# Router logits computed with the router's weights stationary instead of the tokens

**Profiler page.** One profiled execution on the slowest core, in us unless ns is written; L12 is line 12 of the kernel. 1 busy time (PEld: TensorE's weight loads), 2 busy tenths in 40 slices (PEclk: granted clock), 3 DMA queues, 4 the chain that ended last, 5 costly groups with the idle time before them and its releaser, 6 DMA issues.

```text
span 248.8 us, 4662 instructions; the slowest of 8 cores (243.4 to 248.8 us)
## 1 busy us (share of the span) xinstructions
PE 231.9 (93%) x1788; PEld 208.4 (84%) x1788; DVE 163.8 (66%) x452; ACT 122.6 (49%) x252; POOL 60.7 (24%) x102
## 2 busy tenths in 40 slices
PE   4897989989979989999999999999999999999994
PEld 1767979969958778998988879989888788999994
DVE  6047998936727876779984457799544566456752
ACT  2034866886556764354576862555666312132200
POOL 7020215003412750052026620620165202000000
PEclk9999998999999999999999999999999999999999
DMA  6999405002080000000123000001230000100001
GB/s 140 306 303 331 162 2 143 22 0 56 23 248 31 0 3 1 3 0 0 42 68 94 4 0 4 0 0 43 69 96 0 3 0 0 44 0 0 3 0 40
DMA packets 7542, 14.19 MB, mean 57 GB/s; under 512 B 1484, under 2 KB 5600, under 8 KB 7392
## 3 DMA queue, kind: packets, MB, share of 16 engines
q1 hardware_dynamic: 7008, 12.89, 16.8%
q0 software_dynamic: 512, 1.00, 1.7%
HBM read 8.89 MB, written 1.00 MB: 40 GB/s over the span
## 4 chain that ended last, share of the span: by engine, by line
PE 74%; DVE 11%; ACT 8%; issue 3%; DMA 3%; POOL 1%; POOLq 0%; DVEq 0%; ACTq 0%
PE ps L502 68%; PE ps L506 4%; DMA once<-in_first 3%; ACT wide L1015 2%; PE ps L785 1%; ACT qt_up L1006 1%; ACT qt L1006 1%; DVE o L1366 1%; DVE rms L1438 1%; DVE rms L1418 1%; ACT wf L1006 1%; DVE wf L1641 1%; ACT probs L1035 1%; DVE stats L1383 1%; POOL rstd L1265 1%
## 5 line engine op out<-in xcount | busy, mean ns | idle before, releaser
L502 PE MATMUL ps<-xt,wf 128*128 128x326 f32 (+1 forms) x480 | 81.1, 325 | 1.7 <-DVE ht L1347 0.7
L502 PEld LDWEIGHTS ps<-xt,wf 128*128 128x128 f32 (+1 forms) x480 | 68.9, 188 | 7.8 <-issue 3.8
L502 PE MATMUL ps<-w_down_s,ht 128*128 128x192 f32 (+1 forms) x288 | 50.1, 328 | 1.2 <-DVE o L1366 1.2
L502 PEld LDWEIGHTS ps<-w_down_s,ht 128*128 128x128 f32 (+1 forms) x288 | 44.2, 174 | 4.0 <-DVE o L1366 1.9
L1340 DVE SCALAR_TENSOR_TENSOR once<-once,ps 128x326 f32<-128x326 f32 x48 | 23.6, 492 | 30.6 <-ACT once L1023 30.4
L1035 ACT ACTIVATE probs<-ps 128x792 f32<-128x792 f32 (+1 forms) x48 | 31.5, 668 | 19.6 <-PE ps L502 19.2
L1023 ACT ACTIVATE once<-ps 128x326 f32<-128x326 f32 x48 | 21.3, 443 | 26.1 <-PE ps L502 25.9
L1347 DVE TENSOR_TENSOR ht<-once,ps 128x326 f32<-128x326 f32 x48 | 23.8, 495 | 1.6
L1257 POOL TENSOR_TENSOR probs<-probs,const 128x512 f32<-128x512 f32 x16 | 19.4, 1211 | 11.4 <-ACT probs L1035 11.4
L1015 ACT ACTIVATE wide<-h,rstd 128x192 f32<-128x192 f32 (+1 forms) x30 | 14.5, 521 | 11.5 <-POOL rstd L1269 11.5
L1366 DVE SCALAR_TENSOR_TENSOR o<-ps,route,o 128x192 f32<-128x192 f32 (+1 forms) x36 | 13.1, 408 | 7.2 <-PE ps L502 7.2
(11 more groups left out here) (129 smaller groups left out, 370.5 us busy)
## 6 DMA issues: line engine op xcount, KB each, us to landing
ht<-in_w_ffn SPq DMA_DIRECT2D x2, 768.0 KB, 10.6
raw_apart<-in_w_ffn SPq DMA_DIRECT2D x2, 768.0 KB, 14.2
kt<-kt SPq DMA_DIRECT2D x16, 81.5 KB, 2.0
probs<-in_x_cols SPq DMA_DIRECT2D x2, 591.0 KB, 9.3
once<-in_first SPq DMA_DIRECT2D x2, 583.5 KB, 7.1
w_down_s<-in_w_down SPq DMA_DIRECT2D x1, 1152.0 KB, 7.7
probs<-in_w_rows SPq DMA_DIRECT2D x1, 772.0 KB, 8.1
out<-o SPq DMA_DIRECT2D x4, 192.0 KB
```

What stands on the lines that cost most here:

```text
L502: return nc.tensor.matmul(dst, lhs, rhs, start=first, stop=last)
```

**Starting point.**

| | before |
|---|---|
| median of 3 runs | 250.29 us (248.91 to 250.36) |
| the profiled execution's own time | 250.64 us |
| its span on the slowest core | 248.8 us (cores: 243.4 to 248.8) |
| granted TensorE clock, mean of each core | 0.991 to 1.000 |
| TensorE products / weight loads busy | 231.9 us (93%) / 208.4 us (84%) |
| VectorE, ScalarE, GpSimd busy | 163.8, 122.6, 60.7 us (66%, 49%, 24%) |
| chain that ended last, by engine | PE 74%, DVE 11%, ACT 8%, issue 3%, DMA 3% |
| router products, weight loads of them | 48, 191 ns median each |

**Reference program.**

```python
routing_probs = jax.nn.sigmoid(x @ router_w + routing_bias)      # x: tokens x 192, router_w: 192 x 3
scores, indices = jax.lax.top_k(routing_probs, K)                # K = 2 of 3 experts
scores = scores / scores.sum(axis=-1, keepdims=True)
combine_w = (jax.nn.one_hot(indices, E, dtype=x.dtype) * scores[..., None]).sum(axis=-2)
g = jnp.einsum('bsh,ehi->ebsi', x, routed_gate)
u = jnp.einsum('bsh,ehi->ebsi', x, routed_up)
h = jax.nn.silu(g) * u
out_e = jnp.einsum('ebsi,eih->ebsh', h, routed_down)
combined = jnp.einsum('ebsh,bse->bsh', out_e, combine_w)
return shared_out + combined
```

**Patch.** Before, each token tile was the stationary operand and the router's 4 or 8 columns moved: four products for each of three tiles, with token rows as the result. After, the router's weights are stationary and all 326 token columns move: four products, whose result has the logits' 8 rows (3 experts and a spare column, high part and low part) over token columns. ScalarE copies these from PSUM to SBUF, and three transposes bring them to token rows in another bank. VectorE then adds the two parts by a reduction and adds the bias in one instruction. The transposes stand behind the third value group, or one unit later in the last turn; the exp on ScalarE moves behind the third value copy, or two units later in the last turn. TensorE's wait for the biased logits ahead of the transposes of y is gone.

```diff
--- before.py
+++ after.py
@@ -101,6 +101,8 @@
 KEEP_BANK = [0, 1, 6, 7, 0, 1]
 TURNS_AT = [(0, 1), (2,), ()]
 XT_BANK, YT_BANK, EMBED_BANK, ROUTER_BANK, PROJ_BANK = 6, 2, 2, 1, 4
+ROUTE_ROWS_BANK, LONE_ROUTE_ROWS_BANK = 3, 0
+LOGIT_ROWS = 2 * R_COLS
 SPLIT_PARTS = len(SPLIT_AT) - 1
 START_EMBED_BANK, START_XT_BANK, START_YT_BANK = [EMBED_BANK, 4, 5, 3], [XT_BANK, 4], 0
 START_QKV_BANK = [QKV_BANK, [0, 4, 2]]
@@ -253,6 +255,7 @@
         unit_done = signal("unit_done", UNITS)
         down_done = signal("down_done", SUMS)
         router_done = signal("router_done", 1)
+        logits_turned = signal("logits_turned", 1)
 
 
         n1_applied = signal("n1_applied", 1)
@@ -268,6 +271,7 @@
         n2_applied = signal("n2_applied", 1)
         xt2_hi = signal("xt2_hi", 2)
         route_exp = signal("route_exp", 1)
+        logits_kept = signal("logits_kept", 1)
         tanh_done = signal("tanh_done", UNITS)
 
 
@@ -299,7 +303,7 @@
         xt2_lo = signal("xt2_lo", 2)
         route_biased = signal("route_biased", 1)
         route_seen = signal("route_seen", 1)
-        route_low = signal("route_low_added", 1)
+        route_summed = signal("route_summed", 1)
         gate_used = signal("gate_used", UNITS)
         h_ready = signal("h_ready", UNITS)
         summed = signal("summed", SUMS)
@@ -330,6 +334,8 @@
         def q_halves(b):
 
             return (qt[:], qt_up[:])
+
+        logits = rotated[:].rearrange("p a b -> p (a b)")[:, 0:COLS]
 
         def split_part(t, high):
 
@@ -805,12 +811,19 @@
             def router(b):
 
                 both = wr[:, 0:2, :].rearrange("p w c -> p (w c)")
+                mm(ps[0:LOGIT_ROWS, ROUTER_BANK, 0:COLS], both, xt2[:, 0, :], True, False)
+                for w, x in ((0, 1), (2, 2), (2, 3)):
+                    last = mm(ps[0:R_COLS, ROUTER_BANK, 0:COLS], wr[:, w, :], xt2[:, x, :], False, x == 3)
+                last.then_inc(router_done.sem, 1)
+
+
+            def logits_to_rows(b, A):
+
+                pe.wait_ge(logits_kept.sem, logits_kept.at(b, 1))
                 for t in range(TILES):
-                    at, out_rows = 2 * t * R_COLS, ps[0:TILE_COLS[t], ROUTER_BANK]
-                    mm(out_rows[:, at:at + 2 * R_COLS], xt2[:, 0, tile_cols(t)], both, True, False)
-                    for w, x in ((0, 1), (2, 2), (2, 3)):
-                        last = mm(out_rows[:, at:at + R_COLS], xt2[:, x, tile_cols(t)], wr[:, w, :], False, x == 3)
-                last.then_inc(router_done.sem, 1)
+                    last = turned(ps[0:TILE_COLS[t], ROUTE_ROWS_BANK if A else LONE_ROUTE_ROWS_BANK,
+                                     t * LOGIT_ROWS:(t + 1) * LOGIT_ROWS], logits[0:LOGIT_ROWS, tile_cols(t)], LOGIT_ROWS)
+                last.then_inc(logits_turned.sem, 1)
 
 
             def down(e, t, b, L=True, A=True):
@@ -843,6 +856,8 @@
                             score(m, b2, F and m % 2 == 0)
                     if not A and k == LONE_ROUTER_UNIT:
                         router(b3)
+                    if not A and k == LONE_ROUTER_UNIT + 1:
+                        logits_to_rows(b3, A)
                 if A:
                     for g in range(1 if i == 1 else 0, GROUPS):
                         if g == 2:
@@ -850,8 +865,8 @@
                             router(b3)
                         value(g, b2, F)
                 if A:
+                    logits_to_rows(b3, A)
                     down(0, 0, b3)
-                    pe.wait_ge(route_biased.sem, route_biased.at(b3, 1))
                     y_to_rows(b2)
                     if L:
                         norm1_turn(b1, F)
@@ -1070,6 +1085,12 @@
                 copy(y_cols[:, g, :], ps[:, bank, 0:COLS]).then_inc(y_kept.sem, 1)
 
 
+            def keep_logits(b):
+
+                act.wait_ge(router_done.sem, router_done.at(b, 1))
+                copy(logits[0:LOGIT_ROWS], ps[0:LOGIT_ROWS, ROUTER_BANK, 0:COLS]).then_inc(logits_kept.sem, 1)
+
+
             def route_power(b):
 
                 act.wait_ge(route_biased.sem, route_biased.at(b, 1))
@@ -1093,6 +1114,8 @@
                     if i == 1 and k in SPLIT_BEHIND:
                         ffn_high(SPLIT_BEHIND[k])
                     if not A and k == LONE_ROUTER_UNIT:
+                        keep_logits(b3)
+                    if not A and k == LONE_ROUTER_UNIT + 2:
                         route_power(b3)
                     if L and k >= 6:
                         t = (k - 6) // 2
@@ -1107,8 +1130,9 @@
                 if A:
                     for g in range(1 if i == 1 else 0, GROUPS):
                         if g == 2:
-                            route_power(b3)
+                            keep_logits(b3)
                         keep_y(g, b2, VALUE_BANK[g])
+                    route_power(b3)
                 if L:
                     for h in range(2):
                         keep_high(h, xt[:, 2 * h, :], XT_BANK + h, n1_turned, b1, xt_hi)
@@ -1495,18 +1519,17 @@
                 v.tensor_tensor(h1[:, 2], ps[:, PROJ_BANK + 1, 0:DIM], h0[:, b, 2], ALU.add).then_inc(h1_ready.sem, 1)
 
 
-            def route_bias(b):
-
-                dve.wait_ge(router_done.sem, router_done.at(b, 1))
-                z, z_low = (shaped(ps[:], [[2 * R_COLS, TILES - 1], [1, EXPERTS]], ROUTER_BANK * 512 + low * R_COLS)
-                            for low in range(2))
-                z2, z2_low = (ps[0:COLS2, ROUTER_BANK, at:at + EXPERTS]
-                              for at in (2 * (TILES - 1) * R_COLS, (2 * TILES - 1) * R_COLS))
-                v.tensor_tensor(route[:, 0, 0:TILES - 1], z_low, shaped(router_bias[:], [[0, TILES - 1], [1, EXPERTS]]), ALU.add)
-                v.tensor_tensor(route[0:COLS2, 0, TILES - 1], z2_low, router_bias[0:COLS2], ALU.add).then_inc(route_low.sem, 1)
-                dve.wait_ge(route_low.sem, route_low.at(b, 1))
-                v.tensor_tensor(route[:, 0, 0:TILES - 1], z, route[:, 0, 0:TILES - 1], ALU.add)
-                v.tensor_tensor(route[0:COLS2, 0, TILES - 1], z2, route[0:COLS2, 0, TILES - 1], ALU.add).then_inc(route_biased.sem, 1)
+            def route_bias(b, A):
+
+                dve.wait_ge(logits_turned.sem, logits_turned.at(b, 1))
+                bank = ROUTE_ROWS_BANK if A else LONE_ROUTE_ROWS_BANK
+                parts = shaped(ps[:], [[LOGIT_ROWS, TILES - 1], [1, EXPERTS], [R_COLS, 2]], bank * 512)
+                parts2 = shaped(ps[0:COLS2], [[1, EXPERTS], [R_COLS, 2]], bank * 512 + (TILES - 1) * LOGIT_ROWS)
+                v.tensor_reduce(route[:, 1, 0:TILES - 1], parts, AX_X, ALU.add)
+                v.tensor_reduce(route[0:COLS2, 1, TILES - 1], parts2, AX_X, ALU.add).then_inc(route_summed.sem, 1)
+                dve.wait_ge(route_summed.sem, route_summed.at(b, 1))
+                bias = shaped(router_bias[:], [[0, TILES], [1, EXPERTS]])
+                v.tensor_tensor(route[:, 0], route[:, 1], bias, ALU.add).then_inc(route_biased.sem, 1)
 
 
             def route_sum(b):
@@ -1565,15 +1588,15 @@
                             keep_k(g, b2, KEEP_BANK)
                     if i == 1 and k in SPLIT_BEHIND:
                         split_ffn(SPLIT_BEHIND[k])
-                    if k == LONE_ROUTER_UNIT and not A:
-                        route_bias(b3)
+                    if k == LONE_ROUTER_UNIT + 1 and not A:
+                        route_bias(b3, A)
                     if k == 1 and L:
                         dve.wait_ge(s_txt[b1], 64)
                         dve.wait_ge(h0_ready.sem, h0_ready.at(b1, 2))
                         moments(h0[:, b1], stats, stats_chain, b1, rstd, mean_var, n1_moments)
                 if F:
                     if A:
-                        route_bias(b3)
+                        route_bias(b3, A)
                     route_sum(b3)
                     for n in range(3):
                         route_pick(n, b3)
```

**Predicted.** TensorE, 93% busy, was taken to bound the kernel: 1.23 - 0.60 - 0.35 = 0.28 us gained per image, 1.1 us over four images, about 0.5%. Likeliest 249.1 us, from 247.8 to 250.5 in 8 cases of 10.

**After the run.** The edit hardly moved the run time (-0.43%).

| | before | after |
|---|---|---|
| median | 249.98 us | 248.92 us |
| ratio, with its 95% interval | | 0.9957 (0.9940 to 0.9974) |
| span of the profiled execution, slowest core | 248.8 us | 247.7 us |
| TensorE products / weight loads busy | 231.9 / 208.4 us | 230.1 / 204.9 us |
| VectorE, ScalarE busy | 163.8, 122.6 us | 163.6, 124.0 us |

The change makes the kernel 0.43% faster, which is 0.0043 x 250 = 1.1 us (0.65 to 1.5).

The account below looks back on a forecast made before the run.

Parts of the forecast that it names:

- 0.28 us of gain per image: TensorE, per image: 1.23 us of old router products removed, 0.60 us of new products and 0.35 us of transposes added.
- Products: Router on TensorE: four products with 326 moving columns cost 0.15 us each, as in the gated units, 0.60 us together.
- Transposes: TensorE, behind the value products: three added transposes cost at most 0.35 us, from nine in float32 taking 1.04 us.
- The step that was mis-sized: the last turn: Last turn: a unit of 1.5 us covers ScalarE's copy of the logits; the same 0.28 us gain as other images.
- The round trip's latency: Copy done near 98.2, transposes up near 98.75, so no wait; VectorE's later routing chain just fits the reciprocal's 1.35 us wait.
- The forecast's way to a slower kernel: VectorE's later chain overruns the reciprocal's wait, delaying the division and what follows about 0.5 us in three turns: about 251.0 us.

**Why the prediction was right, and the step in it that was mis-sized.**

**Main cause.** The kernel got faster by 0.43% (0.26 to 0.60%), about 1.1 us of 250, because TensorE, which bounds it, spends less time on the router: four products with 326 moving columns take 0.69 us (0.59 in the last turn) where twelve with 4 or 8 took 1.23 us (1.18), and three small transposes give back 0.25 us. The forecast was 249.1 us with 0.28 us of gain per image; measured were 248.92 us, and 0.29, 0.32, 0.26 and 0.12 us in the four turns. (The forecast started from 250.29 us, the median of three runs; twenty runs gave 249.98 us, so the gains compare better than the times.) With the four products issued twice the kernel took 251.15 us, 2.2 us more than after, or 0.59 us per set in the trace, so their time is on the path; a second set of the twelve cost 1.14 us on a core whose clock stayed full. TensorE's wait for the biased logits, which the change dropped, had cost nothing: they were ready 1.5 us before the transposes of y that waited for them.

**Products.** The forecast took 0.15 us each from the units of the same width, 0.60 us. Among units it was 0.59 us. Between value groups it was 0.69 us, with 0.30 us without a load before the value products go on; no run separates what the 0.10 us more are. In the old twelve the weight loads, eight of 128 columns and four of 70, filled the 1.22 us without a gap, though only 4 or 8 columns moved. The Trainium skill, page "TensorE: Matmul & The Clock Gate", section "LDWEIGHTS (loading the stationary operand)", puts a load at its columns divided by 1.2, in ns. By that the twelve would take an estimated 1.09 us; the trace has 1.23 us, and 1.14 us for a second set behind the first, so it roughly agrees.

**Transposes.** They were priced at most at 0.35 us, from nine full ones in 1.04 us, and took 0.25 us. The two errors, 0.09 us too little and 0.10 us too much, cancel in three turns: that those came out at the forecast 0.28 us is in part luck.

**The step that was mis-sized: the last turn.** In the last turn, which has no attention, the router and the transposes stand among the units of gate and up products. The forecast gave this turn the same 0.28 us, reasoning that a unit covers the copy of the logits. It does, but the turn gained 0.12 us, as the forecast had no term for a change of operand height: it priced the transposes at 0.35 us at most, and with the longer unit ahead of them they cost 0.23 + 0.25 = 0.48 us. TensorE's loads stand idle for 0.19 us ahead of the transposes and the unit takes 1.73 us in place of 1.50. With all 128 rows of the buffer transposed there in place of 8, the idle time was gone, and the three transposes still took only 0.37 us. So the cause is the change from operands of 128 rows to one of 8, not the wait for the copy. The trace of the kernel before held the size: where operands of 64 rows follow operands of 128 rows, its loads stand idle for 0.19 to 0.20 us. With the transposes moved behind a group of down products in the other turns, 0.23 us of idle time appeared there as well. Where the change put them, behind value products with operands of 128 x 32, nothing is added: 0.10 us passes there without a load (98.44 to 98.54), and 0.11 us passed at the same place before, ahead of the down products (99.21 to 99.32). The Trainium skill, page "TensorEngine Tiling (Array Packing)", section "Key Properties", says that changing the tiling mode drains TensorE; the trace agrees where full operands go before ones of 8 or 64 rows, with 0.19 to 0.23 us.

**The round trip's latency.** The forecast said that the copy would be done before the transposes come up, and that VectorE's routing chain fits into the 1.35 us for which the reciprocal behind it, that of the row sums, waits for TensorE. Both held: the copy ended 0.6 us early, and that wait shrank to 0.26 us. The forecast's way to a slower kernel, an overrun of that wait, is cheaper than it was put: with the transposes 0.92 us later the wait was gone and in two of three turns only the idle 0.23 us and under 0.1 us more arrived (in the third 0.63 us; 249.95 us in all). A delay 1.0 us longer still made it 252.79 us, with TensorE waiting for the division in all three turns. The price of the round trip is TensorE's alone, its transposes and the idle time ahead of them: without copy and transposes the four turns, each measured on one core from its router to the next or to the last down products, were 1.2 us shorter in sum. The whole time of that kernel (248.45 us, ratio to before 0.9942, 0.9916 to 0.9968) does not show it. In its trace TensorE waited 0.3 to 1.0 us on five cores for the DMA that doubles k, and on each of these one such DMA took 1.1 to 1.8 us to issue in place of 0.58; why it did is open.

**What to carry to other kernels.**

Price a thin product by what TensorE has to load and to move: with the thin operand stationary, four passes of 326 columns were half as dear as twelve loads of token tiles, and here a round trip through ScalarE cost only its transposes where other products stood between. Look for what stands ahead of an operand of few rows: behind products with 128 x 128 operands 0.19 to 0.23 us was lost, nearly as much as the three transposes took themselves, and behind products with 128 x 32 operands nothing was added. Padding to 128 rows took the idle time away and made the transposes 0.12 us longer, so it gave 0.1 us. When an engine off the path gets its work later, look at its last wait and at the slack behind it, turn by turn; here the turn with the fewest transposes between had the least.

**What the runs showed of the hardware that was not expected.**

Twenty-four products with 4 or 8 moving columns, in 2.37 us, were followed by a granted clock of 0.54 from 99 to 102 us on core 1, and six down loads took 1.78 us in place of 0.95. With twelve such products (before) every core shows a clock of 1.00 from 90 to 240 us, and core 6 with twenty-four has a mean of 1.000 over its whole span. The clock fell on five of the eight cores behind the first router group, on four behind the second, on none behind the third and on three in the last turn. The kernel with the doubled narrow set took 8.6 us more than before; cores at full clock needed 5.0 to 5.7 us more, and the clock is the only cause seen for most of the rest. The doubled wide set (eight products with 326 columns) showed nothing of the kind: it added 2.2 us to the whole time for products of 2.35 us, and every core has a clock of 1.00 from 90 to 240 us there too. So twenty-four products with few moving columns were followed by a lower clock in some turns and on some cores, and not in others; what decides it no run here shows.
